# A graph kernel's part-gate pipeline: group sums first in each step, and each part's turns, gates and finish one step apart

## The chip, the cores and the metric

One core of one Trainium2 chip runs the whole program in one launch. The metric is the time on the device in microseconds (us), the median of the runs; lower is better.

## What is computed

Two graph layers over N = 6250 nodes with 256 features and E = 106250 edges. The first makes x1. The second, to which the change belongs, is (`h` is x1 normalised over the nodes):

```
x  = layernorm(x + L0(x, edges))                      # x1
h  = batch_norm(x1) * gamma + beta
a_in  = segment_sum((h @ W_in + b_in)[src] * iw, dst)
a_out = segment_sum((h @ W_out + b_out)[dst] * ow, src)
xi = concat(a_in, a_out) @ W_x2i + b_x2i
hh = h @ W_h2h
input_gate = sigmoid(xi[:, :256] + hh[:, :256])
new_gate   = tanh(xi[:, 256:] + hh[:, 256:])
out = layernorm(x1 + new_gate + input_gate * (h - new_gate))
```

## The kernel before, in words

The edges lie in 928 tiles of 128, sorted by destination, and are taken in groups of U = 4 tiles; R = 4 groups make a round, and 58 rounds (ROUNDS) make the loop. Nodes lie in NB = 49 blocks of 128 rows. The change is in the last loop over the edges, "the loop over x1". For each group (one step of a round) this happens:

- POOL (`gathers`, L527) fetches x1 rows of four tiles from DRAM by four indirect DMAs into one of four slots of rows_buf. Slot r needs its indices (`idx`) and the sums that last read the slot (`sums`).
- VectorE (`in_group`, L1448) makes four one-hot tiles, adds the sums of the group two before to acc (`add1`, L1438, twice), and `in_index` (L1171) writes the indices for slot r of the next round once slot r of this round has landed.
- ScalarE (`weigh`, L690) scales the one-hot tiles by the edge weights.
- TensorE (`in_group`, L943) multiplies them with the gathered rows: the sums of the group. It waits for `scaled`, for the landed rows and for `added`.

In rounds 0 to 38 the same loop also sums a_out from a list in DRAM (L953, L1463, L1443). From round 39 (PART0) on, three node blocks ("parts" here) per round have their share of the gates worked out, 16 rounds with three and round 55 with one; rounds 56 and 57 have none. A part b uses the slot c = b % 3 and passes through these:

- SyncE loads its x1 rows (L403) into part_row[c]; ScalarE copies its a_out sums to part_sum[c] (`take_sum`, L696).
- TensorE turns both (`part_turns`, four transposes, L962 and L964) into bank ps[4 + c]; ScalarE copies them to part_t[c] (`take_part`, L701).
- TensorE multiplies with the weights (`part_gates`, four matmuls, L972) into ps[7], the one bank for all parts.
- VectorE finishes the part (`part_made`, L1472 to L1479) and counts `made`; SyncE stores it (L408), waits for the landing and loads the next x1 rows for that slot.

Each engine runs its own list of instructions in written order; only semaphores join them. TensorE's list per step r is: the gates of part r - 1, the turns of part r, the group's sums. VectorE's is: one-hot and adds, then for r > 0 the finish of part r - 1, then the indices. `part_gates` waits for `made` of the part before it, as both use ps[7]. After the loop a last stage over the 49 blocks adds a_in @ W, opens the gates and writes out.

## Time and profile before

| | us |
|---|---|
| median of 3 runs | 4274.81 |
| lowest, highest run | 4272.20, 4276.49 |
| profiled execution, its own time | 4265.1 |
| its span | 4263.3 |
| busy in the span: TensorE matmul | 3077.0 (72%) |
| POOL | 3010.6 (71%) |
| VectorE | 2895.7 (68%) |
| ScalarE | 1794.6 (42%) |

The span is that of one execution by the hardware profiler; the execution's own time is 1.8 us longer, and it lies 9.7 us under the median of the runs. A share of busy time is an average over all stages, so the stage of the change is read by itself, from about 3611 to 4104 us of the span.

### The profile page before, as it was taken

The page shows a single profiled execution, that of the slowest core. Times are in us where ns is not written, and L with a number is a line of the kernel's source. Part 1 is how long each engine was busy: PE and PEld are TensorE (multiplying, and loading weights), DVE is VectorE, ACT ScalarE, POOL GpSimd, SP SyncE. Part 2 cuts the span into 40 slices and gives each one's busy share as a digit, 9 for nine tenths or more (in the row PEclk, how much of TensorE's full clock was granted, in tenths as well). Part 3 has the DMA queues.
Part 4 walks back from the last instruction along what each step waited for, and adds up shares of the span by engine and source line. Part 5 has one row for each costly group of instructions (what it writes and reads, how often), then busy time and mean ns, then how long its engine had stood idle before and what let it go on. Part 6 is the DMA issues. An engine that isn't in the chain of part 4 may idle for free.

```text
span 4263.3 us, 73075 instructions
## 1 busy us (share of the span) xinstructions
PE 3077.0 (72%) x12374; PEld 2299.0 (54%) x12375; DVE 2895.7 (68%) x7343; ACT 1794.6 (42%) x5460; POOL 3010.6 (71%) x3106
## 2 busy tenths in 40 slices
PE   6567777777777766666666666488888888777776
PEld 2255555555556665455445455377767776444442
DVE  8589999999998755555555555466666665555456
ACT  7366666666666323333333333322222222222236
POOL 7577777777777237777777777777777777666554
PEclk9799999999999889888877877799999999889989
DMA  3145554333333662222222222387787777554445
GB/s 105 57 104 111 110 110 105 103 103 103 103 102 101 217 225 103 102 103 103 102 102 102 103 103 103 115 243 245 244 245 240 241 241 213 153 153 149 149 153 198
DMA packets 386340, 614.91 MB, mean 144 GB/s; under 512 B 180498, under 2 KB 206844, under 8 KB 386044
## 3 DMA queue, kind: packets, MB, share of 16 engines
q0 software_dynamic: 133632, 366.51, 28.1%
q1 hardware_dynamic: 252668, 247.96, 19.1%
q8 instruction: 13, 0.21, 0.0%
q14 instruction: 27, 0.22, 0.0%
HBM read 421.83 MB, written 192.40 MB: 144 GB/s over the span
## 4 chain that ended last, share of the span: by engine, by line
PE 24%; issue 22%; POOL 17%; DMA 16%; DVE 11%; ACT 5%; DVEq 3%; ACTq 1%; POOLq 1%; SPq 0%
POOL rows_buf L527 14%; DMA edge_rows<-rows_buf,idx_out 8%; PE ps L943 5%; PE ps L972 4%; PE ps L953 4%; PE ps L883 4%; DMA msg<-edge_rows 3%; DMA rows_buf<-x_rows,idx_stage 2%; POOL msg L478 2%; DMA rows_buf<-in_x,idx_stage 2%; ACT rows_buf L660 2%; DVE msg L1332 2%; PE ps L868 2%; POOL edge_rows L561 1%; PE ps L817 1%
## 5 line engine op out<-in xcount | busy, mean ns | idle before, releaser
L527 POOL DMA_INDIRECT rows_buf<-x_rows,idx_stage x928 | 965.5, 1040 | 383.3 <-issue 218.8
L527 POOL DMA_INDIRECT rows_buf<-in_x,idx_stage x928 | 905.7, 976 | 315.8 <-issue 274.2
L561 POOL DMA_INDIRECT edge_rows<-rows_buf,idx_out x928 | 914.9, 986 | 300.7 <-issue 203.1
L817 PE MATMUL ps<-rows_buf,onehot_w 128*128 128x256 f32 x1856 | 578.0, 393 | 359.2 <-ACT onehot_w L634 163.1
L660 ACT ACTIVATE rows_buf<-ps,srt 128x257 f32<-128x257 f32 x928 | 398.8, 476 | 795.8 <-PE ps L883 525.5
L629 ACT ACTIVATE msg<-rows_buf,srt 128x64 f32<-128x64 f32 x2088 | 523.8, 334 | 393.0 <-DMA rows_buf<-in_x,idx_stage 387.4
L943 PE MATMUL ps<-rows_buf,onehot_w 128*128 128x257 f32 x1856 | 498.4, 415 | 225.8 <-ACT onehot_w L690 163.1
L690 ACT ACTIVATE onehot_w<-onehot,srt 128x128 f32<-128x128 f32 x928 | 296.5, 390 | 749.4 <-DVE onehot L1448 713.9
L817 PEld LDWEIGHTS ps<-rows_buf,onehot_w 128*128 128x128 f32 x1856 | 335.0, 190 | 488.3 <-issue 260.7
L883 PE MATMUL ps<-acc,onehot 128*128 x1856 | 565.4, 459 | 3.5 <-ACT rows_buf L660 3.5
L819 PE MATMUL ps<-msg,onehot 128*128 128x256 f32 x1856 | 553.8, 380 | 0.0
L943 PEld LDWEIGHTS ps<-rows_buf,onehot_w 128*128 128x128 f32 x1856 | 367.0, 204 | 328.5 <-DVE acc L1438 176.9
L868 PE MATMUL ps<-ident,loc_stage 128*128 128x128 f32 x928 | 180.8, 328 | 417.9 <-DVE loc_stage L1323 417.6
L883 PEld LDWEIGHTS ps<-acc,onehot 128*128 128x128 f32 x1856 | 417.6, 237 | 71.1 <-issue 4.3
L953 PE MATMUL ps<-msg,wbig 128*128 128x257 f32 x1856 | 439.5, 386 | 0.2 <-DVE acc L1443 0.2
L868 PEld LDWEIGHTS ps<-ident,loc_stage 128*128 128x128 f32 x928 | 119.4, 161 | 513.2 <-DVE loc_stage L1323 503.8
L953 PEld LDWEIGHTS ps<-msg,wbig 128*128 128x128 f32 x1856 | 359.7, 194 | 57.9 <-DVE acc L1443 2.1
L819 PEld LDWEIGHTS ps<-msg,onehot 128*128 128x128 f32 x1856 | 353.7, 191 | 50.1
L1361 DVE COPY rows_buf<-srt 128x4 f32 (+1 forms) x232 | 40.3, 174 | 435.5 <-DMA edge_rows<-rows_buf,idx_out 435.4
L1184 DVE TENSOR_TENSOR acc<-acc,ps 128x512 f32 x468 | 318.2, 680 | 4.9 <-PE ps L819 4.4
L634 ACT ACTIVATE onehot_w<-onehot,srt 128x128 f32<-128x128 f32 x928 | 292.8, 386 | 6.8 <-DVE onehot L1205 6.8
L1215 DVE TENSOR_TENSOR prod<-rows_buf,srt 128x192 f32<-128x192 f32 x928 | 270.9, 354 | 5.8
(245 smaller groups left out, 4172.4 us busy)
## 6 DMA issues: line engine op xcount, KB each, us to landing
msg<-edge_rows SPq DMA_DIRECT2D x232, 516.0 KB, 3.8
edge_rows<-prod SPq DMA_DIRECT2D x104, 258.0 KB, 6.7
gate_parts<-msg SPq DMA_DIRECT2D x49, 512.0 KB, 2.8
srt<-gate_parts SPq DMA_DIRECT2D x49, 512.0 KB, 6.2
rows_buf<-in_x,idx_stage POOLq DMA_INDIRECT x928
edge_rows<-rows_buf,idx_out POOLq DMA_INDIRECT x928, 2.4
rows_buf<-x_rows,idx_stage POOLq DMA_INDIRECT x928
srt<-rec_list SPq DMA_DIRECT2D x464, 8.0 KB
```

What stands on the lines that cost most here:

```text
L527: pool.indirect_dma_start(out=rows_buf[:, U * r + u, 0:width], out_offset=None, in_=table, in_offset=bass.IndirectOffsetOnAxis(ap=idx_stag ...
L561: pool.indirect_dma_start(out=rows_dram, out_offset=bass.IndirectOffsetOnAxis(ap=idx_out[:, r, u:u + 1], axis=0), in_=rows_buf[:, U * r + ...
L629: nc.scalar.activation(msg[:, r % 2, u, MUL * (m + 1):MUL * (m + 2)], rows_buf[:, U * r + u, 0:MUL], ACT.Copy, scale=cm)
L660: nc.scalar.activation(rows_buf[:, U * r + u, 0:XD], ps[2 + u][:, 0:XD], ACT.Copy, scale=w).then_inc(o["ready"], 1)
L690: ins = nc.scalar.activation(onehot_w[:, r % 2, u, :], onehot[:, r % 2, u, :], ACT.Copy, scale=w)
L817: pe.matmul(bank[:, 0:D], onehot_w[:, r % 2, u, :], rows_buf[:, U * r + u, 0:D], start=u % 2 == 0, stop=False, skip_group_check=True)
L819: ins = pe.matmul(bank[:, D:2 * D], onehot[:, r % 2, u, :], msg[:, r % 2, u, :], start=False, stop=u % 2 == 1, skip_group_check=True)
L868: ins = pe.transpose(ps[r % 2][:, P * u:P * u + P], loc_stage[:, r % 2, u:u + 1].to_broadcast([P, P]), ident[:, :])
L883: pe.matmul(ps[2 + u][:, 0:XD], onehot[:, r % 2, u, :], acc[:, bass.ds(AD * blocks[2 * r + u // 2], XD)], start=True, stop=True).then_inc( ...
L943: ins = pe.matmul(bank[:, 0:XD], onehot_w[:, r % 2, u, :], rows_buf[:, U * r + u, 0:XD], start=u % 2 == 0, stop=u % 2 == 1, skip_group_che ...
L953: ins = pe.matmul(bank[:, 0:XD], hot_out[:, n % 2, u, :], out_ring[n % 3][:, XR * u:XR * u + XD], start=u % 2 == 0, stop=u % 2 == 1, skip_ ...
L1184: V.tensor_tensor(to, to, ps[pair][:, :], ALU.add).then_inc(k0["added"], 1)
```

## The change

TensorE's list per step becomes: the group's sums, the gates of part r - 1, the turns of part r. VectorE's `in_index` comes right behind `in_group` in every step, and the finish of a part comes one step later: the first part's in step 2, the second's in step 3, the third's in step 0 of the next round. The turns share two banks (ps[4], ps[5]) and the gates two (ps[6], ps[7]); `made` starts at 3, and the waits on `copied` and `made` are set to the part that last used the bank. ScalarE takes the turned part one step later and the next sums at other steps. The last part is finished in round 55.

```diff
--- before.py
+++ after.py
@@ -404,7 +404,7 @@
 
             def part_round(j, parts, following):
                 for c in range(parts):
-                    wait_here(pt["made"], 3 * j + c + 1 + 1)
+                    wait_here(pt["made"], 3 * j + c + 1 + 3)
                     sp.dma_start(part_dram[block_rows(3 * j + c), :], part_row[c]).then_inc(pt_out[c], 16)
                     if c < following:
                         wait_here(pt_out[c], 16 * (j + 1))
@@ -692,32 +692,35 @@
 
             def take_sum(b, c):
                 if not isinstance(b, int) or b >= 3:
-                    act.wait_ge(pt["made"], b - 1)
+                    act.wait_ge(pt["made"], b + 1)
                 nc.scalar.copy(part_sum[c], acc[:, bass.ds(AD * b, XD)]).then_inc(pt["sum"], 1)
 
             def take_part(b, c):
                 act.wait_ge(pt["turns"], b + 1 + 3)
                 act.wait_ge(pt["gates"], b + 1)
-                nc.scalar.copy(part_t[c], ps[4 + c][:, :]).then_inc(pt["copied"], 1)
-
-            def in_round(i, parts, following):
+                nc.scalar.copy(part_t[c], ps[4 + c % 2][:, :]).then_inc(pt["copied"], 1)
+
+            def in_round(i, parts, sums, following):
+                j = i - PART0
                 for r in range(R):
                     weigh(i, r)
-                    if r < parts:
-                        take_part(3 * (i - PART0) + r, r)
-                    if 0 < r <= following:
-                        take_sum(3 * (i - PART0 + 1) + r - 1, r - 1)
+                    if 0 < r <= parts:
+                        take_part(3 * j + r - 1, r - 1)
+                    if sums and r < 2:
+                        take_sum(3 * j + r + 1, r + 1)
+                    if following and r == R - 1:
+                        take_sum(3 * j + 3, 0)
             with act.Fori(0, PART0) as i:
-                in_round(i, 0, 0)
+                in_round(i, 0, False, False)
             act.wait_ge(qs["added"], 2 * LAG + PAIRS)
             for c in range(3):
                 take_sum(c, c)
-            with act.Fori(PART0, PART0 + NB // 3 - 1) as i:
-                in_round(i, 3, 3)
-            in_round(PART0 + NB // 3 - 1, 3, 1)
-            in_round(PART0 + NB // 3, 1, 0)
+            in_round(PART0, 3, False, True)
+            with act.Fori(PART0 + 1, PART0 + NB // 3) as i:
+                in_round(i, 3, True, True)
+            in_round(PART0 + NB // 3, 1, False, False)
             with act.Fori(PART0 + NB // 3 + 1, ROUNDS) as i:
-                in_round(i, 0, 0)
+                in_round(i, 0, False, False)
 
 
             for c in range(3):
@@ -957,29 +960,29 @@
             def part_turns(b, c, j):
                 pe.wait_ge(pt_load[c], 16 * (j + 1))
                 pe.wait_ge(pt["sum"], b + 1)
-                pe.wait_ge(pt["copied"], b + 1)
+                pe.wait_ge(pt["copied"], b + (3, 1, 2)[c])
                 for n in range(2):
-                    pe.transpose(ps[4 + c][:, P * n:P * n + P], part_sum[c][:, P * n:P * n + P], ident[:, :])
+                    pe.transpose(ps[4 + c % 2][:, P * n:P * n + P], part_sum[c][:, P * n:P * n + P], ident[:, :])
                 for n in range(2):
-                    ins = pe.transpose(ps[4 + c][:, D + P * n:D + P * n + P],
+                    ins = pe.transpose(ps[4 + c % 2][:, D + P * n:D + P * n + P],
                                        part_row[c][:, 3 * D + P * n:3 * D + P * n + P], ident[:, :])
                 ins.then_inc(pt["turns"], 1)
 
             def part_gates(b, c):
                 pe.wait_ge(pt["copied"], b + 1 + 3)
-                pe.wait_ge(pt["made"], b + 1)
+                pe.wait_ge(pt["made"], b + (3, 1, 2)[c])
                 for n in range(4):
-                    ins = pe.matmul(ps[7][:, :], part_t[c][:, P * n:P * n + P], (m_out, m_h)[n // 2][:, n % 2, :],
+                    ins = pe.matmul(ps[6 + c % 2][:, :], part_t[c][:, P * n:P * n + P], (m_out, m_h)[n // 2][:, n % 2, :],
                                     start=n == 0, stop=n == 3)
                 ins.then_inc(pt["gates"], 1)
 
             def part_round(i, j, parts):
                 for r in range(R):
+                    in_group(i, r)
                     if 0 < r <= parts:
                         part_gates(3 * j + r - 1, r - 1)
                     if r < parts:
                         part_turns(3 * j + r, r, j)
-                    in_group(i, r)
             with pe.Fori(0, OUT_ROUNDS) as i:
                 for r in range(R):
                     in_group(i, r)
@@ -1034,7 +1037,7 @@
             dve.sem_inc(qs["sums"], 3)
             dve.sem_inc(qs["added"], LAG)
             dve.sem_inc(loops["in"]["scaled"], 2)
-            for name, n in (("turns", 3), ("copied", 3), ("gates", 3), ("made", 1)):
+            for name, n in (("turns", 3), ("copied", 3), ("gates", 3), ("made", 3)):
                 dve.sem_inc(pt[name], n)
             dve.sem_inc(s_sq_ps, 1)
             own.step(V.memset(block_dst[:, :], 0))
@@ -1469,7 +1472,7 @@
             def part_made(b, c):
                 dve.wait_ge(pt["gates"], b + 1 + 3)
                 pre, h, x1 = part_row[c][:, 0:2 * D], part_row[c][:, 2 * D:3 * D], part_row[c][:, 3 * D:4 * D]
-                own.step(V.tensor_tensor(pre, ps[7][:, :], v_h[:, :], ALU.add))
+                own.step(V.tensor_tensor(pre, ps[6 + c % 2][:, :], v_h[:, :], ALU.add))
                 own.step(V.tensor_tensor(h, x1, bn_a[:, :], ALU.mult))
                 own.settle()
                 own.step(V.scalar_tensor_tensor(out=pre, in0=v_out[:, :], scalar=part_sum[c][:, D:XD], in1=pre,
@@ -1503,21 +1506,29 @@
             sources = load_sources(PAIRS, LAG)
             for n in range(LAG):
                 add2(sources[n], n, LAG + PAIRS + n)
-            with dve.Fori(PART0, PART0 + NB // 3) as i:
-                own.loop(i - PART0, 5 * 3)
-                blocks = load_blocks(2 * R * i, 2 * R)
-                for r in range(R):
-                    in_group(i, r, blocks)
-                    if r:
-                        part_made(3 * (i - PART0) + r - 1, r - 1)
-                    in_index(i, r)
-                own.end(NB // 3)
-            with dve.Fori(PART0 + NB // 3, ROUNDS) as i:
+
+            def in_part_round(i, made):
                 blocks = load_blocks(2 * R * i, 2 * R)
                 for r in range(R):
                     in_group(i, r, blocks)
                     in_index(i, r)
-            part_made(NB - 1, 0)
+                    if r in made:
+                        part_made(*made[r])
+            with dve.Fori(PART0, PART0 + 1) as i:
+                own.loop(i - PART0, 5 * 2)
+                in_part_round(i, {2: (0, 0), 3: (1, 1)})
+                own.end(1)
+            with dve.Fori(PART0 + 1, PART0 + NB // 3) as i:
+                own.loop(i - PART0 - 1, 5 * 3)
+                b = 3 * (i - PART0)
+                in_part_round(i, {0: (b - 1, 2), 2: (b, 0), 3: (b + 1, 1)})
+                own.end(NB // 3 - 1)
+            with dve.Fori(PART0 + NB // 3, PART0 + NB // 3 + 1) as i:
+                own.loop(i - PART0 - NB // 3, 5 * 2)
+                in_part_round(i, {0: (NB - 2, 2), 2: (NB - 1, 0)})
+                own.end(1)
+            with dve.Fori(PART0 + NB // 3 + 1, ROUNDS) as i:
+                in_part_round(i, {})
             dve.sem_inc(s_srt_used, 1)
             dve.wait_ge(k1["sums"], R + GROUPS)
             last = load_blocks(PAIRS, LAG)
```

On VectorE, in the loop over rounds with three parts, in step 1 before and in step 2 of the change. A finish is five operations from L1472 (L1475), the indices are L1171 (L1174), the next one-hot L1448 (L1451); an ISA or REGISTER_ALU row is a wait's or an address's register work. Before:

```order
L1472 TENSOR_TENSOR msg<-ps,v_h 128x512
L1473 TENSOR_TENSOR msg<-msg,bn_a 128x256
L85 ISA
L1475 SCALAR_TENSOR_TENSOR msg<-v_out,msg 128x512
L1477 TENSOR_TENSOR msg<-msg,bn_b 128x256
L85 REGISTER_ALU
L1478 TENSOR_TENSOR msg<-msg 128x256
L85 REGISTER_ALU
L1171 ISA
L1171 COPY idx_stage<-srt 128x4
L1448 ISA
L1448 TENSOR_TENSOR onehot<-srt,iota_row 128x512
```

The change:

```order
L1174 COPY idx_stage<-srt 128x4
L1473 REGISTER_ALU
L1475 TENSOR_TENSOR msg<-ps,v_h 128x512
L1476 TENSOR_TENSOR msg<-msg,bn_a 128x256
L85 REGISTER_ALU
L1478 SCALAR_TENSOR_TENSOR msg<-v_out,msg 128x512
L1480 TENSOR_TENSOR msg<-msg,bn_b 128x256
L85 REGISTER_ALU
L1481 TENSOR_TENSOR msg<-msg 128x256
L85 REGISTER_ALU
L1451 ISA
L1451 TENSOR_TENSOR onehot<-srt,iota_row 128x512
```

The indices stood between a finish and the next one-hot; now they stand ahead of the finish, and the one-hot follows the finish directly.

On TensorE, from the head of the same loop (L962 and L964, now L965 and L967, are the turns; L943, now L946, a group's sums; L972, now L975, the gates). Before:

```order
L962 MATMUL ps<-ident,msg 128x128 x2
L964 MATMUL ps<-ident,msg 128x128 x2
L938 ISA
L939 ISA
L940 ISA
L943 MATMUL ps<-rows_buf,onehot_w 128x257 x4
L969 REGISTER_ALU
L972 MATMUL ps<-m_out,wbig 128x512 x2
L972 MATMUL ps<-m_h,wbig 128x512 x2
L959 REGISTER_ALU
L962 MATMUL ps<-ident,msg 128x128 x2
```

The change:

```order
L946 MATMUL ps<-rows_buf,onehot_w 128x257 x4
L961 ISA
L962 ISA
L963 REGISTER_ALU
L965 MATMUL ps<-ident,msg 128x128 x2
L967 MATMUL ps<-ident,msg 128x128 x2
L941 REGISTER_ALU
L943 ISA
L946 MATMUL ps<-rows_buf,onehot_w 128x257 x4
L972 REGISTER_ALU
L975 MATMUL ps<-m_out,wbig 128x512 x2
```

The sums of step 0 and step 1 now both stand ahead of the first part's gates, which before stood ahead of step 1's sums.

## Rows read from the trace of the kernel before

**Rows 1.** Stretches: length, PE, PEld, DVE, ACT, POOL busy (x), PEclk, DMA share, GB/s.
```profile
2770.00:3605.00 835.00, 714.24 (x3094) 591.97 (x3094) 555.58 (x1315) 198.03 (x620) 645.26 (x613) 0.98 0.79 241
3611.23:4050.04 438.81, 342.81 (x1091) 208.16 (x1089) 223.55 (x496) 125.64 (x351) 266.39 (x262) 0.89 0.49 150
```

**Rows 2.** Who waited for whom, 3615 to 4050 us: total, times, longest.
```profile
DVE msg L1472 <- PE ps L972: 167.6, 48, 7.4
...
POOL rows_buf L527 <- DVE idx_stage L1171: 74.8, 58, 2.5
...
PE ps L943 <- ACT onehot_w L690: 69.4, 15, 4.7
```

**Rows 3.** Timeline, one round: start, us, engine, line, operation [idle before <-releaser].
```profile
3761.59 1.96 PE L972 MATMUL ps<-m_out,wbig 128*128 128x512 f32 x4 [0.67 <-DVEq L1479]
...
3765.30 0.69 DVE L1472 TENSOR_TENSOR msg<-ps,v_h 128x512 f32<-128x512 f32 x1 [1.88 <-PE ps L972]
...
3765.53 1.90 PE L943 MATMUL ps<-rows_buf,onehot_w 128*128 128x257 f32 x8
3765.81 0.59 ACT L701 COPY prod<-ps 128x512 f32<-128x512 f32 x1 [1.79 <-PE ps L964]
...
3768.11 1.95 PE L972 MATMUL ps<-m_out,prod 128*128 128x512 f32 x4 [0.67 <-DVEq L1479]
3768.17 0.17 DVE L1171 CAST idx_stage<-srt 128x4 int32 x1 [0.26 <-DVE msg L1478]
...
3771.81 0.69 DVE L1472 TENSOR_TENSOR msg<-ps,v_h 128x512 f32<-128x512 f32 x1 [1.88 <-PE ps L972]
...
3776.17 0.69 DVE L1448 TENSOR_TENSOR onehot<-srt,iota_row 128x512 f32<-128x512 f32 x1 [1.32 <-issue]
...
3777.09 1.28 ACT L690 ACTIVATE onehot_w<-onehot,srt 128x128 f32<-128x128 f32 x4 [2.07 <-DVE onehot L1448]
...
3777.84 0.69 DVE L1448 TENSOR_TENSOR onehot<-srt,iota_row 128x512 f32<-128x512 f32 x1
...
3778.59 3.79 PE L943 MATMUL ps<-rows_buf,onehot_w 128*128 128x257 f32 x8 [4.64 <-ACT onehot_w L690]
...
3782.17 2.35 PE L972 MATMUL ps<-m_out,wbig 128*128 128x512 f32 x4
...
3786.27 0.69 DVE L1472 TENSOR_TENSOR msg<-ps,v_h 128x512 f32<-128x512 f32 x1 [6.84 <-PE ps L972]
```

**Rows 4.** Timeline of TensorE, a group's sums with work right behind, rounds 0 to 38.
```profile
3584.97 1.90 PE L943 MATMUL ps<-rows_buf,onehot_w 128*128 128x257 f32 x8
...
3586.71 1.90 PE L953 MATMUL ps<-msg,wbig 128*128 128x257 f32 x8
```

**Rows 5.** Timeline of POOL: a gather beside a finish, and gathers with nothing beside.
```profile
3766.47 1.46 POOL L527 DMA_INDIRECT rows_buf<-x_rows,idx_stage  x1 [0.30 <-issue]
...
4056.72 0.94 POOL L527 DMA_INDIRECT rows_buf<-x_rows,idx_stage  x1 [1.91 <-PE ps L943]
4057.97 0.95 POOL L527 DMA_INDIRECT rows_buf<-x_rows,idx_stage  x1 [0.30 <-issue]
...
4096.37 0.95 POOL L527 DMA_INDIRECT rows_buf<-x_rows,idx_stage  x1 [0.30 <-issue]
```

**Rows 6.** SyncE's two transfers of a part: time to landing, min/median/max (L408, then L403).
```profile
DMA to landing us min/median/max: 2.6/2.8/3.1
...
DMA to landing us min/median/max: 2.2/2.5/3.2
```

**Rows 7.** Timeline: the loop's last sums, and the adds behind the loop.
```profile
4099.35 3.79 PE L943 MATMUL ps<-rows_buf,onehot_w 128*128 128x257 f32 x8 [1.23 <-DMA rows_buf<-x_rows,idx_stage]
...
4104.45 0.42 DVE L1438 TENSOR_TENSOR acc<-acc,ps 128x257 f32 x1 [2.40 <-issue]
```

**Rows 8.** Timeline of TensorE, sums behind idle time, rounds 0 to 38.
```profile
2812.54 2.67 PE L943 MATMUL ps<-rows_buf,onehot_w 128*128 128x257 f32 x8 [2.82 <-ACT onehot_w L690]
...
3415.62 2.00 PE L943 MATMUL ps<-rows_buf,onehot_w 128*128 128x257 f32 x8 [2.58 <-ACT onehot_w L690]
```

## The prediction

> **What bounds the kernel now.** I read the busy time by stretch first, then the waits of the stretch that the change touches, then one of its rounds on the timeline. The 16 rounds with three parts take 438.81 us from the first one-hot of round 39 to that of round 55, so 27.43 each. No engine is full there: POOL is busy 266.39 of 438.81 us, TensorE 342.81, VectorE 223.55, and TensorE's mean granted clock is 0.89; in the stretch ahead it is 0.98 [rows 1]. So a ring of waits sets the round, not an engine. The waits name it: VectorE stood 167.6 us for the gates of L972 (48 times), TensorE 69.4 us for the scaled one-hots (15 times), and POOL 74.8 us for indices (58 times) [rows 2]. On the timeline the ring is followed by its starts [rows 3]. Gates at 3761.59, their finish at 3765.30, the next gates at 3768.11: one bank ps[7] makes gates and finish alternate, 6.52 us a part, of which 3.71 are gates and 2.81 a finish. After the third finish (3771.81) come the indices, the registers of the next round and the one-hot (3776.17), then ScalarE's scaling (3777.09), TensorE's sums (3778.59), and only then the first gates (3782.17), whose finish starts at 3786.27. Summed: 6.52 + 6.51 + 4.36 + 2.42 + 3.58 + 4.10 = 27.49, the measured round to 0.06. Those sums of step 0 come after 4.64 us of idle TensorE and take 3.79 us; sums at full clock take 1.90, and follow-on work starts 1.74 after their start [rows 4]. POOL needs 16 gathers a round at 0.95 + 0.30 us [rows 5] = 20.0, plus what stretches them: their mean in the stretch is 266.39 / 262 = 1.017 us, so 16 x 0.07 = 1.1 more, 21.1 in all. It is 6.3 us short of being the bound.
>
> **The change, part by part.** No operation is added to or taken from the stretch; all cost is in order and waits.
>
> *Gates and finish no longer alternate.* With two banks the second part's gates need not wait for the first part's finish, and VectorE meets gates that TensorE issued a step before. I walk the new ring from the start of the second part's gates (time 0, in step 2) through the legs that end last, each a difference of two starts in [rows 3], unless said otherwise:
> 1. gates to their finish, 3761.59 to 3765.30: 3.71. VectorE is there by then: the first gates started at -5.68 (legs 7 and 8), their finish at -1.97, the one-hot of step 3 2.87 later at 0.9, and after another 1.67 it stands at 2.6 and waits.
> 2. finish, registers of the next round, one-hot of step 0: 3771.81 to 3776.17 less the cast of 0.17 that now comes earlier: 4.19.
> 3. one-hot, adds, indices: 1.67 (3776.17 to 3777.84); behind them stands the third part's finish, no longer the next one-hot. Its gates start at 3.94 + 1.74 = 5.68 and are usable at 9.39; VectorE comes at 9.57. That is 0.18 in hand, so this leg is a close race, but either side gives the same sum within 0.2.
> 4. finish to the one-hot of step 1: 2.87 (3765.30 to 3768.17, where the cast stood).
> 5. one-hot, scaling, sums of step 1: 2.42 (3776.17 to 3778.59).
> 6. those sums at full clock until the first part's gates of this round: 1.74 [rows 4].
> 7. first gates, turns, until the sums of step 2: 3.94 (3761.59 to 3765.53).
> 8. sums until the second gates: 1.74.
>
> Sum: 22.28 us a round, against 27.43: 5.15 saved, times 16 = 82.4 us. What changed is that the ring holds two sets of gates and two finishes where it held three of each.
>
> *Sums first in each step* lets TensorE run step 0's sums without gates ahead; they start at 10.3 (7.90 + 2.42), turns end at 12.5, and TensorE idles until 14.9. The sums of step 0 thereby leave the ring. Priced in the legs.
>
> *Indices ahead of a finish.* POOL's 74.8 us of waiting goes, 4.5 us a round, but POOL is not in the ring, so this is worth nothing by itself. VectorE now waits for landed rows ahead of a finish; the slot of step 3 is free at 5.9 (3.94 + 1.9), its rows are in at 12.9 (5.0 of gathers, and 2.0 from the end of a gather, 4096.37 + 0.95, to the sums that wait for it, 4099.35 [rows 5, 7]), and they are used at 26.2 (3.94 + 22.28). If that cover of 13 us were gone, the finish behind the wait would be late by as much.
>
> *ScalarE* moves each copy of turned parts one step on. The copy of the first part waits behind step 1's scaling and ends at 15.2 (the scaling ends at 12.44 + 0.92 + 1.28, copying takes 0.59 [rows 3]), and its gates start at 16.6; hidden by 1.4. *SyncE* keeps its order: store (2.8 to land), then load (2.5) [rows 6], 5.3 behind a finish. The first part's finish is done by 0.9 and its slot's next turns come at 12.1: hidden by 6.
>
> *Round 55 and the end.* From round 55 on gathers are the bound. From the one-hot of step 0 at 4050.04 [rows 1] to the first gather of round 56 at 4056.72 [rows 5] are 6.7 us, as TensorE's sums there ran slow. In the new order it is 2.42 + 1.9 = 4.4, and eight sets of gathers follow as before (last start 4096.37) [rows 5], perhaps 1 us stretched by two finishes: 1.5 less. The last finish leaves the end, but there TensorE's last sums run until 4103.1 (4099.35 + 3.79) and the adds start at 4104.45 behind them, not behind the finish [rows 7]: nothing.
>
> Total -83.9 us. The profiled execution is 4265.1, so 4181.2; it lay 9.7 under the median of 4274.8, so the median should be **4191 us**.
>
> **A rule weighed.** Step 1's sums now follow 2.4 us of idle TensorE. Behind 2.58 us the sums took 2.00 us, and behind 2.82 us 2.67 [rows 8], so mostly at 2.4 GHz; 4.64 us gave 3.79, at 1.2 GHz [rows 3]. My sum takes full clock. The Trainium skill ("TensorE: Matmul & The Clock Gate", Part 1) says that the slow clock is the idle state and that activity must release it, so a mostly idle stretch of a round could bring it back. By that rule the sum would be the clock rival's, below.
>
> **Rivals.**
> 1. *The clock falls in every round.* Idle 1.1, busy 2.2, idle 2.4 in a row: none of the gaps of rounds 0 to 38 that I read has another so near. Then legs 6 and 7 run partly slow: 3.58 instead of 1.74, and gates 0.4 later (4.10 from start to finish instead of 3.71): 2.2 a round. 82.4 - 36 gives a gain of 48: **4227**. For: 0.89 in this stretch now. Against: the gap halves, and gaps up to 2.6 ran fast.
> 2. *POOL becomes the bound*, if leg 2 or 3 is shorter than read. Floor 21.1 a round: gain 101 + 1.5, **4172**. With no stretched gathers 20.0 would give 4154, the lower end of anything.
> 3. *Slower: gathers and VectorE block each other.* The gather that ran beside the finish of 3765.30 took 1.46 instead of 0.95 [rows 5]. VectorE has four one-hots of 0.69 and three finishes of 2.87, less their first operation of 0.69 that reads PSUM [rows 3]: 9.3 us a round with both operands in SBUF. Should gathers be held for all of it, POOL needs 20.0 + 9.3 = 29.3 a round: 1.9 x 16 = 30 slower, **4305**. It decides from 7.4 us of stretch a round on, 27.4 less 20.0. Against: now it is 1.1 of 9.3, and denser work (27.4 / 22.3) raises that to 1.4. The Trainium skill ("SBUF — State Buffer", "Who interferes with whom") says that a VectorE instruction with two SBUF inputs and a GpSimd instruction that reads SBUF exclude each other until the first is done. The trace shows an eighth of that.
> 4. *No change: the parts' own transfers hold the ring*, or another wait keeps the alternation. A store and a load would have to take 11 us longer together than now; nothing in [rows 6] (at most 3.1 and 3.2) speaks for it. About 4275.
>
> **How the numbers follow.** Forecast with a round between 21.7 and 22.9: 0.53, its own range 4181 to 4201. POOL's floor: 0.13. Clock, wholly or partly: 0.24. Slower by blocking: 0.05. No change or little: 0.05. The range reaches from below POOL's floor, 4168, past the clock case, to 4236. A measurement of this kernel can tell 0.2%, some 9 us. Faster by more: 0.91, within: 0.03, slower: 0.06.
>
> **What would show it.** In the changed profile: one-hots of step 0 22.3 apart; VectorE's waits for the gates once a round, after the second part's gates and hardly after the third's; TensorE's idle time ahead of step 1's sums about 2.4 us and ahead of step 0's about 1.1, sums at 1.9 to 2.0 us and a clock over 0.95 (3.8 us sums would be rival 1); POOL waiting about 1 us a round, for freed slots; gathers at a mean of 1.03 (1.4 and more would be rival 3); the first gather of round 56 4.4 us behind that round 55 one-hot. I am wrong if sets of gates and finishes still alternate, or if a round stays over 25 us at full clock.

## The result and the profile after

| | us |
|---|---|
| kernel before, median of 4 runs | 4273.51 |
| changed kernel, median of 4 runs | 4201.02 |
| lowest, highest run | 4197.59, 4224.15 |
| profiled execution, its span | 4201.88, 4200.1 |

The change is faster: the ratio to the kernel before is 0.9842 [0.9823, 0.9861], 72.5 us between the medians; 83.9 were forecast. The two profiled spans, 4263.3 and 4200.1, differ by 63.2 us. The other 9.3 belong to no stretch: the profiled execution of the kernel before took 4265.1, 8.4 below its median, and that of the changed kernel 4201.88, 0.9 above its own. The 63.2 divide so:

| stretch | before | after | difference | forecast |
|---|---|---|---|---|
| start to the first one-hot of round 39 | 3611.23 | 3614.44 | +3.2 | 0 |
| 16 rounds, 39 to 54 | 438.81 | 374.29 | -64.5 | -82.4 |
| first one-hot of round 55 to the adds behind the loop | 54.41 | 52.62 | -1.8 | -1.5 |
| from those adds to the end | 158.85 | 158.75 | -0.1 | 0 |

The first row lies ahead of the loop's changed part; I take it for spread between two executions. The main shortfall is in the second. Busy time by stretch of the changed kernel (length; then PE, PEld, DVE, ACT, POOL busy; granted clock, DMA share, GB/s), to set beside [rows 1]:

```profile
2770.00:3605.00 835.00, 712.62 (x3083) 590.87 (x3084) 559.83 (x1326) 199.33 (x624) 643.75 (x618) 0.97 0.79 242
3614.44:3988.73 374.29, 324.29 (x1085) 199.09 (x1086) 214.25 (x491) 121.01 (x352) 262.94 (x262) 0.94 0.57 173
```

The same work in 64.5 us less; the clock rose from 0.89 to 0.94, but not to 1.0. A round takes 23.39 on average. The timeline of the changed kernel shows one round, from a start of the second part's gates (3743.27) to the next one (3765.55):

```profile
3741.30 0.69 DVE L1475 TENSOR_TENSOR msg<-ps,v_h 128x512 f32<-128x512 f32 x1 [4.55 <-PE ps L975]
...
3743.27 1.88 PE L975 MATMUL ps<-m_out,wbig 128*128 128x512 f32 x4
...
3746.90 0.69 DVE L1475 TENSOR_TENSOR msg<-ps,v_h 128x512 f32<-128x512 f32 x1 [1.01 <-PE ps L975]
...
3751.22 0.69 DVE L1451 TENSOR_TENSOR onehot<-srt,iota_row 128x512 f32<-128x512 f32 x1 [1.71 <-issue]
...
3752.80 0.68 DVE L1475 TENSOR_TENSOR msg<-ps,v_h 128x512 f32<-128x512 f32 x1
...
3753.64 2.00 PE L946 MATMUL ps<-rows_buf,onehot_w 128*128 128x257 f32 x8 [1.16 <-ACT onehot_w L690]
...
3755.77 0.69 DVE L1451 TENSOR_TENSOR onehot<-srt,iota_row 128x512 f32<-128x512 f32 x1 [0.37 <-DVE msg L1481]
...
3758.10 2.00 PE L946 MATMUL ps<-rows_buf,onehot_w 128*128 128x257 f32 x8 [2.02 <-ACT onehot_w L690]
...
3759.94 1.88 PE L975 MATMUL ps<-m_out,wbig 128*128 128x512 f32 x4
...
3763.80 1.90 PE L946 MATMUL ps<-rows_buf,onehot_w 128*128 128x257 f32 x8
3765.55 1.88 PE L975 MATMUL ps<-m_out,wbig 128*128 128x512 f32 x4
```

Read it by the eight legs: 3.63 to the finish, 4.32 to the one-hot of step 0, 1.58 to the third finish, 2.97 to the one-hot of step 1, 2.33 to its sums, 1.84 to the first gates, 3.86 to the sums of step 2, 1.75 to the second gates. That sums to 22.28, the ring as forecast. Single legs are off by up to 0.13 either way, and these errors cancel.

Not all rounds are like this one. The one-hots of step 0 start 22.28 apart (five rounds, 21.96 to 22.33) or 23.97 apart (ten rounds, 23.96 or 23.97, and one last of 23.50). The sums of step 1 in four rounds, and the first gates behind them in two, on TensorE's timeline:

```profile
3643.31 2.00 PE L946 MATMUL ps<-rows_buf,onehot_w 128*128 128x257 f32 x8 [2.03 <-ACT onehot_w L690]
...
3665.62 3.68 PE L946 MATMUL ps<-rows_buf,onehot_w 128*128 128x257 f32 x8 [2.03 <-ACT onehot_w L690]
...
3780.37 2.45 PE L946 MATMUL ps<-rows_buf,onehot_w 128*128 128x257 f32 x8 [2.02 <-ACT onehot_w L690]
...
3782.62 3.17 PE L975 MATMUL ps<-m_out,wbig 128*128 128x512 f32 x4
...
3972.12 3.04 PE L946 MATMUL ps<-rows_buf,onehot_w 128*128 128x257 f32 x8 [2.03 <-ACT onehot_w L690]
...
3974.95 2.57 PE L975 MATMUL ps<-m_out,wbig 128*128 128x512 f32 x4
```

Behind the same 2.03 us of idle TensorE the sums take 2.00 in four of the five short rounds (the first has no such wait). In two of the eleven long ones they take 3.68, nearly all of them at 1.2 GHz, and the gates behind keep their 1.88. In the other nine only their later part ran slow, 2.45 to 3.04, and the first two of the gates' four matmuls with them, 3.17 to 2.57 in place of 1.88; from the sums to the second pair of gates it is 1.69 longer either way. Ten long rounds at 1.69 more and the last at 1.22, less 0.3 in the first, make 17.8 us, and 374.29 less 16 x 22.28 is 17.8. The whole shortfall of the rounds is there, on the face of the trace; whether the clock is its cause is for the experiments.

The waits of the changed kernel in these rounds (3612 to 3970 us; total, times, longest):

```profile
DVE msg L1475 <- PE ps L975: 97.2, 30, 6.2
...
PE ps L946 <- ACT onehot_w L690: 51.3, 30, 5.6
POOL rows_buf L527 <- PE ps L946: 30.0, 19, 1.9
...
POOL rows_buf L527 <- DVE idx_stage L1174: 8.2, 27, 0.3
```

Against [rows 2], VectorE's wait for gates fell from 167.6 to 97.2, and POOL's for indices from 74.8 to 8.2 in somewhat less time. POOL now waits 1.6 at a time, 2.0 a round, for slots that the sums free.

### The profile page after: what moved, and what is told of

Its sections match the earlier page's. It is cut to its first block, busy times and chain, and to the rows that moved or that the text cites. A ratio compares the mean times of both kernels' runs of the same rounds, so it can differ in the third digit from the quotient of the medians.

```text
span 4200.1 us, 73024 instructions
## 1 busy us (share of the span) xinstructions
PE 3069.1 (73%) x12374; PEld 2299.6 (55%) x12375; DVE 2888.7 (69%) x7343; ACT 1790.1 (43%) x5460; POOL 3005.5 (72%) x3106
## 4 chain that ended last, share of the span: by engine, by line
PE 24%; issue 21%; POOL 16%; DMA 16%; DVE 11%; ACT 5%; DVEq 4%; ACTq 1%; POOLq 1%; SPq 1%
POOL rows_buf L527 13%; DMA edge_rows<-rows_buf,idx_out 8%; PE ps L946 5%; PE ps L886 4%; PE ps L956 4%; DMA msg<-edge_rows 3%; PE ps L975 3%; DMA rows_buf<-in_x,idx_stage 2%; DMA rows_buf<-x_rows,idx_stage 2%; POOL msg L478 2%; PE ps L871 2%; DVE msg L1335 2%; ACT rows_buf L660 2%; PE ps L820 1%; PE ps L822 1%
## 5 line engine op out<-in xcount | busy, mean ns | idle before, releaser
L527 POOL DMA_INDIRECT rows_buf<-x_rows,idx_stage x928 | 955.8, 1030 | 320.3 <-issue 230.6
L946 PE MATMUL ps<-rows_buf,onehot_w 128*128 128x257 f32 x1856 | 481.5, 405 | 197.8 <-ACT onehot_w L690 154.3
L820 PEld LDWEIGHTS ps<-rows_buf,onehot_w 128*128 128x128 f32 x1856 | 335.6, 190 | 491.0 <-issue 257.5
L886 PE MATMUL ps<-acc,onehot 128*128 x1856 | 578.5, 468 | 4.3 <-ACT rows_buf L660 4.3
L946 PEld LDWEIGHTS ps<-rows_buf,onehot_w 128*128 128x128 f32 x1856 | 356.4, 199 | 298.1 <-DVE acc L1441 180.1
```

The lines of the kernel that those rows point to most:

```text
L527: pool.indirect_dma_start(out=rows_buf[:, U * r + u, 0:width], out_offset=None, in_=table, in_offset=bass.IndirectOffsetOnAxis(ap=idx_stag ...
L820: pe.matmul(bank[:, 0:D], onehot_w[:, r % 2, u, :], rows_buf[:, U * r + u, 0:D], start=u % 2 == 0, stop=False, skip_group_check=True)
L886: pe.matmul(ps[2 + u][:, 0:XD], onehot[:, r % 2, u, :], acc[:, bass.ds(AD * blocks[2 * r + u // 2], XD)], start=True, stop=True).then_inc( ...
L946: ins = pe.matmul(bank[:, 0:XD], onehot_w[:, r % 2, u, :], rows_buf[:, U * r + u, 0:XD], start=u % 2 == 0, stop=u % 2 == 1, skip_group_che ...
```

## The experiments

The kernels were run in three groups, each against the kernel before on its own chip (medians 4266.39 for e1, e3 and e4; 4263.07 for e2, e5, e6 and e7; 4259.13 for e8 to e11), so ratios are compared. A round's length is the distance of two one-hots of step 0. Two versions of different groups are compared by their ratios, each of which is known to about 0.0017, or 7 us.

**e1: the banks alone.** The kernel before, with two banks for the gates and two for the turns, in its old order.

```diff
-                pe.wait_ge(pt["made"], b + 1)
+                pe.wait_ge(pt["made"], b + (3, 1, 2)[c])
...
-                    ins = pe.matmul(ps[7][:, :], part_t[c][:, P * n:P * n + P], ...
+                    ins = pe.matmul(ps[6 + c % 2][:, :], part_t[c][:, P * n:P * n + P], ...
```

> The kernel before with one part of the change done: two banks for gates and two for turns, all orders as before. Ring theory: second gates at 5.68 instead of 6.52 behind the first, third at 11.36, its finish at 15.07, the one-hot of step 0 at 19.43, sums at 21.85 behind some 4.8 us of idle TensorE, so at 1.2 GHz, 3.58 and 0.39: 25.8 a round against 27.4: 26 us less than before, 4247 (4235 to 4255). Rival, that the banks are most of the change's gain: near 4201.

Measured 4240.02, ratio 0.9939 [0.9922, 0.9955]: 26.4 us faster. Rounds alternate between 25.04 and 26.17. So banks alone give somewhat over a third of the change, its gates and finishes overlap, and yet step 0's sums still run slow behind 4.6 us:

```profile
3798.03 3.79 PE L943 MATMUL ps<-rows_buf,onehot_w 128*128 128x257 f32 x8 [4.58 <-ACT onehot_w L690]
```

**e2: the change with one gate bank.** Gates all in ps[7], waiting for `made` of the part before.

```diff
-                pe.wait_ge(pt["made"], b + (3, 1, 2)[c])
+                pe.wait_ge(pt["made"], b + 3)
...
-                    ins = pe.matmul(ps[6 + c % 2][:, :], ...
+                    ins = pe.matmul(ps[7][:, :], ...
```

> The changed kernel with one part undone: all gates in ps[7], each waiting for the finish of the part before. Ring theory: gates and finish alternate over the first three parts, 6.52 a part: gates 0, finish 3.71, second gates 6.52, their finish 10.23, third gates 13.04, usable 16.75, third finish, 2.87 to the one-hot of step 1, 2.42, 1.74: 23.8 a round at full clock against 22.28, some 25 with the clock's falls: 24 us slower than the changed kernel, 4225 (4215 to 4240). Rival, that the order alone breaks the ring: 4201.

Measured 4214.34, 0.9889 [0.9873, 0.9906]. From round 41 to 53 every round takes 23.79 to 23.85, at a clock of 0.99; round 40 took 25.60, behind slow sums. Against the change's undisturbed rounds the second bank is worth 1.56; against its mean of 23.39 only 0.45, as e2 keeps its clock and the change doesn't. The difference of the ratios, 0.0047, is 20 us, more than the rounds' 7; the rest, 13 us, is little more than the two ratios leave open, and is not explained. So the later finish and the new order with one bank already bring the ratio down to 0.9889, further than two banks alone (e1). TensorE stands idle for longer at a time here than in the change, and the clock stays up in all of these rounds:

```profile
3741.03 2.00 PE L946 MATMUL ps<-rows_buf,onehot_w 128*128 128x257 f32 x8 [2.66 <-ACT onehot_w L690]
...
3749.34 1.96 PE L975 MATMUL ps<-m_out,wbig 128*128 128x512 f32 x4 [0.70 <-DVEq L1482]
```

**e3: indices behind the finish.** The change, with `in_index` moved back behind `part_made`.

```diff
                     in_group(i, r, blocks)
-                    in_index(i, r)
                     if r in made:
                         part_made(*made[r])
+                    in_index(i, r)
```

> The changed kernel with one part undone: the indices behind the finish in a step again. Ring theory: POOL is not in the ring and its slots have 13 us in hand, so nothing but the 0.17 of a cast twice in the ring less once: +0.2 a round, 4201 to 4207, and POOL waits for indices again. Rival, that the early indices feed POOL in time: 2.9 a round more, 4247.

Measured 4203.08, 0.9856 [0.984, 0.9873], not to be told from the change. Yet its rounds are 23.03 and 24.7 long, mostly by turns, 0.75 more than the change's two kinds; there are fewer long ones, and that hides about half of it in the mean. The cast now stands in the ring twice, on VectorE's timeline of e3:

```profile
3795.32 0.22 DVE L1174 CAST idx_stage<-srt 128x4 int32 x1 [0.26 <-DVE msg L1481]
3797.34 0.69 DVE L1451 TENSOR_TENSOR onehot<-srt,iota_row 128x512 f32<-128x512 f32 x1 [1.80 <-issue]
...
3801.82 0.17 DVE L1174 CAST idx_stage<-srt 128x4 int32 x1 [0.36 <-DVE msg L1481]
3802.07 0.69 DVE L1451 TENSOR_TENSOR onehot<-srt,iota_row 128x512 f32<-128x512 f32 x1
```

With its wait, each costs more than the 0.17 of the cast itself. From the second finish (3792.45) to the one-hot it is 4.89, in the change 4.32; from the third (3798.86) 3.21 against 2.97. POOL waits 40.6 us for indices (3612 to 3970 us), and is in no leg of the ring.

**e4: each finish in its old step.** The change in all but this: the finish comes in the step in which its gates are issued.

```diff
-                in_part_round(i, {0: (b - 1, 2), 2: (b, 0), 3: (b + 1, 1)})
+                in_part_round(i, {1: (b, 0), 2: (b + 1, 1), 3: (b + 2, 2)})
```

> The changed kernel with one part undone: each finish in the step of its gates again, not one later; sums first and two banks stay. Ring theory: sums, gates, finish, one-hot, scaling, sums become one ring of 1.74 + 3.71 + 2.87 + 2.42 = 10.74 in each step, and 35.2 a round (4.19 + 1.67 + 2.42 + 1.74 + 3.71 + 2 x 10.74) at full clock, up to 2.2 more a step at the low one: 190 to 290 us slower than the changed kernel, 4390 to 4490, so slower than before the change. Rival, that banks and sums first carry the gain: 4240 at most.

Measured 4510.55, 1.0569 [1.0551, 1.0586]: slower than the kernel before by 244 us, and than the change by some 310 (from the ratios), and above the 4390 to 4490 that I expected: a step takes 13.74, where I had 10.74 and up to 2.2 for the clock. The timeline of e4:

```profile
3794.39 0.69 DVE L1475 TENSOR_TENSOR msg<-ps,v_h 128x512 f32<-128x512 f32 x1 [8.62 <-PE ps L975]
...
3797.28 0.69 DVE L1451 TENSOR_TENSOR onehot<-srt,iota_row 128x512 f32<-128x512 f32 x1 [0.28 <-DVE msg L1481]
...
3799.61 3.79 PE L946 MATMUL ps<-rows_buf,onehot_w 128*128 128x257 f32 x8 [4.83 <-ACT onehot_w L690]
...
3803.20 3.18 PE L975 MATMUL ps<-m_out,wbig 128*128 128x512 f32 x4
...
3808.13 0.69 DVE L1475 TENSOR_TENSOR msg<-ps,v_h 128x512 f32<-128x512 f32 x1 [9.17 <-PE ps L975]
```

Finish, one-hot, scaling, sums, gates, finish: a closed ring in each step, 13.74 us, with TensorE idle for 4.83 in it; behind that the sums (3.79) and most of the first gates (3.18) run at 1.2 GHz, and the mean clock is 0.78 (3640 to 3960 us). Rounds take 41.7 and 43.6. Sums first without a later finish is a loss; only with the later finish does this order of TensorE's list pay.

**e5: gates first again.** The change, with TensorE's list back to gates, turns, sums.

```diff
                 for r in range(R):
-                    in_group(i, r)
                     if 0 < r <= parts:
                         part_gates(3 * j + r - 1, r - 1)
                     if r < parts:
                         part_turns(3 * j + r, r, j)
+                    in_group(i, r)
```

> The changed kernel with one part undone: TensorE's list per step is gates, turns, sums again, as before; VectorE's and ScalarE's lists, the banks and the finish one step later stay. Ring theory: the first part's gates no longer stand behind step 1's sums, only behind the turned copy, which ScalarE makes after step 1's scaling. Legs: 3.71 + 4.19 + 1.67 + 2.87, then 0.92 + 1.28 + 0.59 + 0.2 to the gates, 3.94 to the sums, 1.74 to the next gates: 21.1 a round, and POOL's floor is 21.1 too. Against 23.4 a round measured in the changed kernel that is about 32 us less: 4169 (4160 to 4185). Rival, that sums first is itself a gain: slower than 4201, about 4225.

Measured 4173.32, 0.9785 [0.9769, 0.9802], better than the change. Rounds take 20.92, five of them 22.6. The first gates no longer stand behind the sums of step 1 and their one-hots; they wait for ScalarE's copy (31.3 us in 15 waits, one a round, 3640 to 3960 us). That wait is the only stretch of over 0.2 us in which TensorE is idle in these rounds, and it is the same in the long ones and the short:

```profile
3729.31 1.98 PE L975 MATMUL ps<-m_out,wbig 128*128 128x512 f32 x4 [2.09 <-ACT wbig L701]
...
3771.15 2.79 PE L975 MATMUL ps<-m_out,wbig 128*128 128x512 f32 x4 [2.09 <-ACT wbig L701]
```

**e6: as e5, with the copy in the step of its turns.**

```diff
-                    if 0 < r <= parts:
-                        take_part(3 * j + r - 1, r - 1)
+                    if r < parts:
+                        take_part(3 * j + r, r)
```

> As the run with gates first, and ScalarE copies the turned part in the step of its turns, as before the change. Ring theory: no copy in the ring, so its longest ring is TensorE's own work, 18.8 a round, and POOL sets the round: 16 x 1.25 = 20.0 and 1.1 to 1.5 of stretch. 21.1 to 21.6 a round, POOL's idle time ahead of gathers mostly the 0.30 of each; 4160 to 4172. Rival, a ring I have not seen: over 22.3 a round with POOL idle for 1 us or more in each, 4185 and more.

Measured 4166.17, 0.978 [0.9763, 0.9796]. Rounds are irregular, 20.3 to 22.3 behind a first of 19.0, 21.06 on average, about the floor that rival 2 gave POOL (21.1). In the total it is not to be told from e5. Waits of e6, 3640 to 3960 us:

```profile
POOL rows_buf L527 <- issue: 63.7, 209, 0.3
DVE idx_stage L1174 <- DMA rows_buf<-x_rows,idx_stage: 63.5, 34, 3.6
```

POOL never stands longer than 0.3 us, the distance between two gathers, while VectorE waits for landed rows.

**e7: the gap filled.** The change, with two matmuls that nobody reads behind the turns of step 0 (added work).

```diff
+            def fill(j):
+                pe.wait_ge(pt["made"], 3 * j + 2)
+                pe.matmul(ps[7][:, :], ident[:, :], m_h[:, 0, :], start=True, stop=True)
+                pe.matmul(ps[7][:, 0:D], ident[:, :], m_h[:, 0, 0:D], start=True, stop=True)
```

> The changed kernel with two matmuls added behind the turns of step 0 (1.3 us, into ps[7], whose content is used up), in the idle time ahead of step 1's sums; the result is unchanged. Clock theory: 10 of 15 rounds take 23.97 instead of 22.28 as TensorE's clock falls to 1.2 GHz behind the two gaps; with one of them filled all rounds take 22.3, 16 x 1.1 = 18 us less: 4183. Rival, that gathers or transfers lengthen those rounds: some 23.4 a round on average as now, 4201, or longer if the matmuls are in the way (4215).

Measured 4183.91, 0.9815 [0.9798, 0.9831]. Its timeline, and its busy time by stretch:

```profile
3752.88 2.00 PE L946 MATMUL ps<-rows_buf,onehot_w 128*128 128x257 f32 x8 [1.17 <-ACT onehot_w L690]
...
3755.16 1.02 PE L981 MATMUL ps<-m_h,ident 128*128 128x512 f32 x2
...
3756.02 0.59 PE L982 MATMUL ps<-m_h,ident 128*128 128x256 f32 x2
...
3757.35 2.00 PE L946 MATMUL ps<-rows_buf,onehot_w 128*128 128x257 f32 x8 [0.74 <-ACT onehot_w L690]
```

```profile
3640.00:3960.00 320.00, 291.56 (x1034) 178.00 (x1034) 195.36 (x450) 110.58 (x323) 231.29 (x233) 1.00 0.63 184
```

The gap is 0.74 instead of 2.03, the clock 1.00, and all fourteen rounds from the second on take 22.27 to 22.35. No useful instruction was moved, so the 23.97 were the clock's, and the idle time ahead of step 1's sums is what they need. In the total the gain is less plain (0.9798 to 0.9831 against 0.9823 to 0.9861): it is the rounds that show it.

**e8: e5 with the same two matmuls**, behind the sums of step 0.

> The run with gates first (copy late) and the two filling matmuls behind step 0's sums, where TensorE waited 2.1 us for the copy in each round. Clock theory: the rounds of 22.6 of that run (5 of 15) go, all take 20.9; some 8 us less than that run and 32 + 8 = 37 less than the changed kernel on the same chip. Rival, that POOL's floor of 21.1 already sets them: no difference from the run with gates first, 27 less than the changed kernel.

Measured 4161.21, 0.9772 [0.9754, 0.9789]. Fourteen rounds take 20.92 to 20.98, at a clock of 1.00 (3640 to 3960 us). It is 30.5 us under the changed kernel on the same chip (e11), and not to be told from e6. Here too POOL sets the pace: it never stands longer than 0.3 us, and its 1.007 + 0.30 us a gather, times 16, make 20.9.

```profile
3640.00:3960.00 320.00, 305.14 (x1094) 189.71 (x1093) 208.88 (x476) 114.54 (x335) 245.69 (x244) 1.00 0.64 193
```

```profile
POOL rows_buf L527 <- issue: 64.6, 212, 0.3
```

**e11: the changed kernel again**, beside e8.

> The changed kernel itself, on the chip of these runs, as the measure for the run with gates first and filling: ratio to before 0.984 as on record, rounds of 22.3 and 24.0.

Measured 4191.70, 0.9853 [0.9831, 0.9874]. Rounds: four of 22.27 to 22.32, then ten of 23.96 to 23.98. Both kinds repeat on another chip, but which rounds are long does not.

**e9, e10: more work for POOL.** One small memset ahead of each four gathers, in the change (e9) and in e6 (e10).

```diff
                         wait_here(k["sums"], R * i + r + 1)
+                        if load:
+                            wait_here(s_load, R * i + r + 1)
+                            nc.gpsimd.memset(half_row[:, 16 * r:16 * r + 16], 0.0).then_inc(s_load, 1)
```

> The changed kernel with one small memset on POOL ahead of each four gathers of this loop (the result is unchanged). Read in the rounds of three parts alone, since the rounds before are POOL's. Ring theory: POOL has 1.2 us in hand in a 22.28 round, so up to 0.3 us a memset costs nothing: one-hots of step 0 still 22.3 or 24.0 apart. Rival, that POOL sets the changed kernel's round: four memsets' time longer each.

> The same memsets in the run with gates first and the copy early, whose round I hold to be POOL's. Theory: the round grows from 21.2 by four memsets with their gaps, 1 to 3 us in all, while the changed kernel's stays. Rival, that another ring sets that round: it stays at 21.2.

One run each: 4197.74 and 4162.37. The rounds of e9 are 22.3 and 24.0 as before, those of e10 as irregular as in e6. They decide nothing: the memset took 0.11 to 0.14 us and lay within the 0.30 that stand ahead of a gather anyway, so POOL got no load.

**e12: e6 with three chained memsets** ahead of each four gathers, each waiting for the one before.

> One memset ahead of four gathers cost nothing: its 0.13 us lay inside the 0.30 us that stands ahead of each gather. So now three in a row, each waiting for the one before, in the run with gates first and the copy early. Theory that POOL sets its round: POOL is taken for 0.3 to 0.8 us more in each step, read from the trace, and the round of three parts grows from 21.2 by four times that, 22.4 to 24.4. Rival, that TensorE's or VectorE's ring sets it with POOL just beside: it grows by clearly less than four times that.

One run, 4401.83 (before, one run: 4265.78). POOL's timeline of e12:

```profile
4005.08 1.13 POOL L532 DMA_INDIRECT rows_buf<-x_rows,idx_stage  x1 [0.30 <-issue]
4006.20 0.18 POOL L530 MEMSET half_row<- 128x64 f32 x1
4006.53 0.15 POOL L530 MEMSET half_row<- 128x64 f32 x1 [0.15 <-POOL half_row L530]
4006.84 0.15 POOL L530 MEMSET half_row<- 128x64 f32 x1 [0.15 <-POOL half_row L530]
4007.54 0.95 POOL L532 DMA_INDIRECT rows_buf<-x_rows,idx_stage  x1 [0.55 <-issue]
```

From the end of one gather (4006.21) to the next it is 1.33 instead of 0.30, so 1.03 more a step (I expected 0.3 to 0.8) and 4.1 a round. The mean round with three parts went from 21.06 to 25.48, by 4.4, above the 24.4 at which my range for it ended. What is added to POOL is paid in full: in e6 POOL sets the round. It does so in the rounds before these as well, by the total: 58 x 4.1 = 238, against 236 between the two times, which come from two chips.

## Why the prediction held, and where it did not

**The number.** The median is 4201.0, 10.0 above the forecast. It lies at the very end of the range that I gave the ring (4181 to 4201), and the mean round of 23.39 lies outside the 21.7 to 22.9 that belong to it: what came about is rival 1 in part. In medians the miss is small by luck. The profiled execution took 4201.88 where the sum had 4181.2, 20.7 more: 17.8 in the rounds, 3.2 ahead of them, less 0.4 behind. The 9.7 that I added for the distance of the median from the profiled execution did not come again (it was -0.9), and hid half of that.

**The ring.** That 22.28 would be the new round was right to 0.07 wherever the clock stayed up (four rounds here and four in e11, nearly all of e7), with the legs' errors cancelling. The same way of adding legs, used after the result, gave 23.8 for one bank (e2, measured 23.84) and 25.8 for banks alone (e1, 25.6 on average).

**The step that failed is full clock for legs 6 and 7** ("My sum takes full clock"). I put the slow clock at nothing there: it measured 17.8 in the 16 rounds. Rival 1 named what happened, slow sums and slow first gates behind idle 1.1, busy 2.2, idle 2.4 in a row (measured 1.16, 2.4, 2.03), but priced it at 2.2 in every round; it was 1.69 in ten of sixteen and 1.22 in one. The argument against it was that single gaps up to 2.58 ran fast [rows 8]; the gap here was shorter still and the sums ran slow behind it. e7 and e8 show that the idle time, and not something else in the round, is the cause. But the reason that rival 1 gave, two gaps near each other, is not borne out: e5 has one gap of 2.1 a round and its clock fell in five rounds, while e2, with 2.65 and two of 0.7 in each round, kept it in thirteen in a row. What sets it stays open. The slow stretch does not keep to the round: in the last nine long rounds it begins 0.07 us earlier in each (sums 2.45, 2.52, 2.60 and so on to 3.04, the gates shorter by as much), in e11 likewise, and in e9, whose rounds are 0.05 longer, by 0.12. The Trainium skill ("TensorE: Matmul & The Clock Gate", Part 1) calls the slow clock the idle state that activity must release; e4 and e7, at 0.78 and 1.00, agree; which of the change's equal rounds fall to 1.2 GHz is not settled by any run here.

**Sums first was priced as a gain, and as part of this change it is a loss.** I let step 0's sums leave the ring and did not ask what the first gates pay, which now stand behind step 1's sums and one-hots (legs 4 to 6). Taking the old order back with all else of the change gives 20.92 a round (e5, e8), 1.36 less at full clock, or 22 us in 16 rounds, and in e5 only five rounds are long. As POOL sets the pace at 20.92 (e8), the order itself may be worth more than these 1.36.

**The signposts.** VectorE waits for gates twice a round, not once: 4.55 for the first part's, which the forecast walked through without noting, and 1.0 for the second's; none for the third's, as said. Idle TensorE ahead of step 1's sums was 2.03, not 2.4, as the turns ended 0.3 later than walked. POOL waited 2.0 a round for slots, not 1. A gather took 262.94 / 262 = 1.00 us on average, not 1.03.

**Rival 2** did not come about in the change, where POOL waits 2.0 us a round for slots. That there is such a floor e6 and e12 show; at 21.1 it was put slightly high, as e8's rounds take 20.92. **Rival 3** did not either: the denser VectorE work did not stretch gathers. The Trainium skill ("SBUF — State Buffer", "Who interferes with whom") has a VectorE instruction with two SBUF inputs and a GpSimd instruction that reads SBUF exclude each other; by this trace's mean (1.00 against 0.95), a twentieth of a gather is what such blocking can have cost here. **Rival 4** is out by the result itself.

**The tail.** -1.8 against -1.5, but by luck. My own terms there, 6.7 less 4.4 and 1 for stretched gathers, make 1.3 and not 1.5. Measured, the first gather of round 56 came 4.9 behind the one-hot, 1.8 sooner, and the eight sets were stretched by 1.15: 0.6 less to the last gather (45.69, before 46.33). Another 1.15 came where I put nothing: the last sums began 0.1 sooner and took 3.35 instead of 3.79, and the adds followed 0.7 behind their end instead of 1.3. That this is due to the finish no longer standing behind the loop was not tried.

**Indices ahead**: put at nothing by themselves, they are worth 0.75 a round by e3, for in e3 the cast and its wait stand in legs 2 and 4 (0.57 and 0.24 longer). I had counted only the cast.

## What to carry to other kernels

When a ring of waits sets a loop, write its legs down as differences of starts, and after each reordering ask of every piece of work which leg it left and which it entered; here TensorE's reordering shortened one leg and lengthened another, and the old order with the later finishes was better by 1.36 us a round. A finish that reads another engine's product belongs a step behind it: without that step, the same change is 5.7% slower than before. A second bank adds to it and is not what it hangs on (23.84 a round with one bank, 22.28 with two). Where TensorE stands idle for 2 us in each round, do not put the clock's loss at nothing: here it came in some of the equal rounds and not in others. Fill the gap if free work is at hand. When one ring is shortened, look for the next bound at once: at 20.9 a round it was POOL's gathers.

## What the runs showed that was not expected

- Rounds of the change have one of two lengths, 22.28 or 23.97, on two chips, apart from the first ones and the last. The long ones are equal though the slow stretch lies elsewhere in each, as what the sums gain the gates behind them lose.
- One gap of 2.1 us a round in TensorE's work brought the slow clock in five rounds of e5; gaps of 2.6 to 2.7 in e2, one a round beside two of 0.7, brought it in none of thirteen in a row.
- Two useless matmuls of 1.6 us a round made a kernel faster, by 12 to 16 us between the ratios (0.9815 against 0.9842 and 0.9853) and by 1.69 in each round that had been long.
- The 0.30 us between two gathers on POOL swallows a memset of 0.13 us; three chained ones cost 1.03.
